# Running the first batch's gate selection and expert routing inside the attention ahead of each

## The chip, the cores and the metric

The kernel runs on one core of a Trainium2 chip, in one launch. The metric is the device time of that launch in microseconds (us), the median over several runs. Engines: TensorE (PE in the profile, PEld for its weight loads), VectorE (DVE), ScalarE (ACT), GpSimd (POOL) and SyncE (SP), which issues the DMAs. Each engine works through its own instructions in the order in which they are written, and semaphores order the engines among each other.

## The reference

The model is four layers, each a gated cross-attention and a gated feed-forward, on 4 batches of 512 tokens of width 128, all in float32. Two of the feed-forwards, cut to the part that matters here:

```python
def _L0_ffn_ref(x, Wq, Wkv, Ws, Wd, Wo):            # mixture of heads: 8 heads, 5 experts each, 3 kept
    ss = sigmoid(x @ Ws).reshape(b, t, H, E)
    sd = sigmoid(x @ Wd).reshape(b, t, H, E)
    ss_g, sd_g = ss * _topk_mask(ss, K), sd * _topk_mask(sd, K)
    q = einsum('bthed,bthe->bhtd', q5, sd_g)          # q5, k5, v5: projections of x by all 5 experts
    ...
def _L2_ffn_ref(hidden_states, router_weight, e_score_bias, ...):   # 32 experts, 6 per token, one shared
    routing_weights = softmax(xf @ router_weight.T)
    _, top_idx = top_k(routing_weights + e_score_bias, TOP_K)
    top_w = take_along_axis(routing_weights, top_idx); top_w = top_w / clip(top_w.sum(), NORM_MIN)
    combine = zeros((T, E)).at[arange(T)[:, None], top_idx].add(top_w)
    ...
x = x + tanh(g_xattn[0]) * _L0_xattn_ref(_layernorm(x), ctx, ctx, mask, ...)
x = x + tanh(g_ffn[0]) * _L0_ffn_ref(_layernorm(x), ...)
...
x = x + tanh(g_xattn[2]) * _L2_xattn_ref(_layernorm(x), ctx, ctx, ...)
x = x + tanh(g_ffn[2]) * _L2_ffn_ref(_layernorm(x), ...)
```

The layer norm of a token needs that token alone. So the selection of heads for batch 0 needs only batch 0's output of the attention ahead, and so does the routing.

## The kernel before

The tokens stay in SBUF as 16 tiles of 128 (`g.x`), four tiles a batch (`TPB`). Five stages follow each other, each in a `stage(nc)` that ends with a barrier over all engines: `first_attention`; `mixture_of_heads`; `middle` (second attention, its feed-forward, third attention); `mixture_and_last_layer`, the fused stage (32 experts, fourth attention, routing of the last layer); `run_experts`.

An attention is a software pipeline over tiles. `step(k, s)` in `first_attention`, and `pe_step`, `act_step`, `dve_step` and `pool_step` in `halved_attention` for the other two, work in step k on the scores of tile k, on the probabilities of tile k - 1 (ten transposes, then the product with the values) and on the output of tile k - 2 (transpose of `mixed`, product with `wo`, sum into x, statistics). Steps 16 and 17 only drain the pipeline. In `first_attention` step 16 VectorE also casts four constants (`ident_bf`, `ones_bf`, `in_front`, `pick`).

`mixture_of_heads` begins with the front of batch 0: `centre`, `normalise(0)` on ScalarE (four tiles), `turn_next(0)` (four transposes), `keep_next(0)`, `gate_logits(0)`, `sigmoids(0)`, and on VectorE 15 `gate_step`s that rank five sigmoids a head by comparisons and leave `gated`. The loop over 12 `parts` comes behind it: for a part, TensorE makes five products (512 columns, two passes each in float32) into `banks`; ScalarE and VectorE scale them by `gated` on the way out, and GpSimd adds them up. The front of batch b + 1 runs inside the loop of batch b: `normalise` at its start, the transposes behind part 1 (`NEXT_X`), the logits in part 2 (`NEXT_LOGITS`), the gate steps one per pair of heads later on.

`mixture_and_last_layer` begins in the same manner with batch 0: `normalise(0)` on VectorE, `turn_next(0)`, `keep_next(0)`, `route_logits(0)`, and `route(0, i)` for i from 0 to 16: softmax in two parts (`SOFT_1` = 2, `SOFT_2` = 3), best six (4 and 6), weights (7, 8, 12) and a split into three bf16 parts (14); then `turn_weights(0)` and `keep_weights(0)`. The loop over units comes behind it: per unit the products `ps_g` and `ps_u`, Silu, their product, times `ps_c` (the weight of the unit's experts, made from `comb_t`), and the product down. Unit 0 of each batch is the shared expert, which needs no weight. The routing of batch b + 1 runs inside the units of batch b.

## Time and profile before

| | us |
|---|---|
| median of 3 runs (1390.77 to 1396.63) | 1395.05 |
| the profiled execution | 1395.83 |
| its span, first to last instruction | 1394.0 |
| first attention, to the start of the head stage | 118.7 |
| mixture of heads and `middle`, to the start of the fused stage | 729.6 |
| fused stage, to the start of the experts | 327.4 |
| experts and output | 218.3 |

TensorE is busy for 1247.8 us of the span (90%), VectorE for 864.6 (62%), ScalarE for 701.8 (50%) and GpSimd for 636.7 (46%). The mean granted clock of TensorE is 0.947 of full speed. Matmuls are pipelined, so a busy TensorE isn't TensorE at its peak. The times of stages are those between their first instructions in the profiled execution; busy times of engines overlap.

### The profile page before, as it was taken

What the parts mean: (1) busy time and instruction counts of PE and PEld (TensorE: products, weight loads), DVE (VectorE), ACT (ScalarE), POOL (GpSimd) and SP (SyncE); (2) the same over time, 40 slices, a digit from 0 to 9 for tenths busy, and PEclk for the clock granted to TensorE, in tenths of its full rate; (3) what the DMA queues carried; (4) which work ended last, traced back from release to release, by engine and by line L of the source; (5) the groups of instructions that cost most, each with busy time, mean ns of one, the idle gap of its engine ahead of it and who ended that gap; (6) DMA issues with size and microseconds to landing.
All of it is one profiled execution on the core that took longest, in us unless ns stands there. A gap on an engine that the chain in (4) does not pass through costs nothing. (4 is left out here: it accounts for less than half of the span.)

```text
span 1394.0 us, 22585 instructions
## 1 busy us (share of the span) xinstructions
PE 1247.8 (90%) x7350; PEld 865.4 (62%) x7350; DVE 864.6 (62%) x1997; ACT 701.8 (50%) x1902; POOL 636.7 (46%) x733
## 2 busy tenths in 40 slices
PE   7997999999999999969999995999989851999995
PEld 5884467457547646748855883444434321999994
DVE  6884767776786776648746884667766330344444
ACT  4553467457547646737645672254545430444440
POOL 5651744772682597343311220002755764455550
PEclk9996999999999999979999996999999985999997
DMA  9950000000000000000000002000111002678857
GB/s 350 409 242 0 1 1 1 1 0 2 1 1 1 1 1 4 7 1 1 1 7 4 2 1 102 0 0 18 65 42 51 25 23 83 208 277 294 299 207 277
DMA packets 57107, 105.12 MB, mean 75 GB/s; under 512 B 20302, under 2 KB 38962, under 8 KB 56352
## 3 DMA queue, kind: packets, MB, share of 16 engines
q1 hardware_dynamic: 45984, 89.46, 17.6%
q0 software_dynamic: 8704, 13.17, 2.8%
q8 instruction: 60, 0.98, 0.3%
q10 hardware_dynamic: 2304, 1.05, 0.3%
q14 instruction: 55, 0.45, 0.1%
HBM read 72.52 MB, written 35.23 MB: 77 GB/s over the span
## 5 line engine op out<-in xcount | busy, mean ns | idle before, releaser
L1954 PE MATMUL moh_banks<-sb_moh_wp,moh_x_t 128*128 128x512 f32 x480 | 222.0, 605 | 4.5 <-ACT wide_space L2036 4.0
L2209 DVE TENSOR_TENSOR wide_space<-moh_banks,moh_gated 128x1024 f32<-128x1024 f32 x96 | 116.9, 1218 | 58.3 <-PE moh_banks L1954 46.2
L1954 PEld LDWEIGHTS moh_banks<-sb_moh_wp,moh_x_t 128*128 128x128 f32 x480 | 87.4, 192 | 98.2 <-issue 83.9
L1509 POOL DMA_INDIRECT buffers<-mx_rows,mx_slot_u x128 | 126.2, 986 | 41.6 <-issue 41.6
L1715 DVE TENSOR_TENSOR ex_hid<-ex_ps,ex_sil 128x480 f32<-128x480 f32 x64 | 42.1, 658 | 132.7 <-PE ex_ps L1635 111.1
L2036 ACT ACTIVATE wide_space<-moh_banks,moh_gated 128x64 f32<-128x64 f32 x384 | 83.6, 328 | 67.3 <-PE moh_banks L1954 41.6
L2199 DVE TENSOR_REDUCE moh_ntop<-moh_banks 128x1 f32<-128x512 f32 x120 | 77.1, 684 | 64.1 <-PE moh_banks L1892 63.8
L2261 POOL TENSOR_TENSOR moh_half<-moh_spread 128x640 f32<-128x640 f32 x32 | 50.3, 1584 | 134.3 <-DVE moh_spread L2191 134.3
L2045 ACT ACTIVATE moh_probs<-moh_banks,moh_ntop 128x512 f32<-128x512 f32 x120 | 81.6, 687 | 47.8 <-DVE moh_ntop L2199 47.8
L1264 ACT ACTIVATE mx_act_out<-mx_ps_g 128x512 f32<-128x512 f32 x80 | 47.8, 597 | 107.9 <-PE mx_ps_g L1140 104.1
L1746 POOL DMA_INDIRECT chosen<-ex_out,ex_rows x80 | 79.1, 988 | 31.5 <-POOL ex_pad_p L1744 18.9
L1635 PE MATMUL ex_ps<-ex_x_t,sb_moh_wp 128*128 128x160 f32 x576 | 88.4, 304 | 0.3 <-ACT ex_x_t L1670 0.3
L2283 POOL TENSOR_TENSOR moh_total<-moh_total,wide_space 128x512 f32<-128x512 f32 x64 | 84.3, 1317 | 7.4 <-POOL moh_total L2279 0.4
L1635 PEld LDWEIGHTS ex_ps<-ex_x_t,sb_moh_wp 128*128 128x128 f32 x576 | 81.8, 194 | 0.7 <-issue 0.7
L1470 DVE TENSOR_TENSOR mx_part<-mx_ps_u,mx_act_out 128x512 f32<-128x512 f32 x64 | 44.2, 690 | 59.7 <-PE mx_ps_u L1143 38.5
L1905 PE MATMUL moh_banks<-consts,moh_probs 128*128 128x128 f32 x512 | 70.1, 279 | 2.4 <-DVE wide_space L2209 1.6
L1140 PE MATMUL mx_ps_g<-mx_x_t,sb_moe_wg 128*128 128x512 f32 x136 | 70.9, 603 | 0.0
L1143 PE MATMUL mx_ps_u<-mx_x_t,sb_moe_wu 128*128 128x512 f32 x136 | 70.8, 602 | 0.0
L2064 ACT COPY moh_p_t<-moh_banks 128x512 f32<-128x512 f32 x128 | 68.7, 596 | 4.1 <-PE moh_banks L1905 4.1
L1905 PEld LDWEIGHTS moh_banks<-consts,moh_probs 128*128 128x128 f32 x512 | 54.8, 140 | 25.7 <-issue 21.4
L1892 PE MATMUL moh_banks<-moh_k_t,moh_q_t 64*128 64x256 f32 x480 | 68.9, 401 | 1.8 <-ACT moh_probs L2045 1.8
L1165 PE MATMUL mx_sum_t<-mx_hidden,sb_moe_wd 128*128 128x512 f32 x136 | 69.9, 595 | 0.0
(356 smaller groups left out, 2885.6 us busy)
## 6 DMA issues: line engine op xcount, KB each, us to landing
sb_moh_wp<-in_l_experts SPq DMA_DIRECT2D x48, 576.0 KB, 6.2
ex_w<-in_l_experts SPq DMA_DIRECT2D x16, 576.0 KB, 7.1
chosen<-zero_rows SPq DMA_DIRECT2D x16, 512.0 KB, 14.2
buffers<-no_tokens SPq DMA_DIRECT2D x10, 772.0 KB, 22.8
ex_rows<-buffers SPq DMA_DIRECT2D x16, 482.5 KB, 3.8
sb_moh_wp<-chosen SPq DMA_DIRECT2D x14, 512.0 KB, 8.6
sb_moh_wp<-in_moh_wp SPq DMA_DIRECT2D x1, 3840.0 KB, 19.3
l0x_v_bd<-in_l0x_v SPq DMA_DIRECT2D x4, 720.0 KB, 9.9
```

Of the source, the lines that this page charges most:

```text
L1140: nc.tensor.matmul(ps_g[s][:, :], wg[:, u, :], xs, start=True, stop=True).then_inc(gate_made, 1)
L1143: nc.tensor.matmul(ps_u[s][:, :], wu[:, u, :], xs, start=True, stop=True).then_inc(up_made, 1)
L1509: nc.gpsimd.indirect_dma_start(g.buffers[:, :], bass.IndirectOffsetOnAxis(ap=slot_u[:, s, j, k:k + 1], axis=0), rows[:, s, j, k, :], None, ...
L1635: last = nc.tensor.matmul(bank[s][:, c, :], w(e)[:, first + c, :], x_t[:, q % 2, i * CAP:(i + 1) * CAP], start=True, stop=True)
L1746: nc.gpsimd.indirect_dma_start(g.chosen[:, :], bass.IndirectOffsetOnAxis(ap=rows[:, q % RG, n, D:D + 1].bitcast(U32), axis=0), out[:, n, : ...
L1905: last = nc.tensor.transpose(turn_p[i % 2][:, c, :], probs[:, i % 4, c * P:(c + 1) * P], g.ident)
L1954: nc.tensor.matmul(banks[:, e, :], x_t[:, b % 2, j, :], w["moh_wp"][:, kind * ME + e, :], start=True, stop=True).then_inc(projected, 1)
L2036: last = nc.scalar.mul(prod[:, m % 2, 0, h * MD:(h + 1) * MD], banks[:, 0, h * MD:(h + 1) * MD], gated[:, j, 1 if kind == 0 else 0, h, 0:1])
L2045: nc.scalar.activation(probs[:, u % 4, :], score_bank(u)[:, :], ACT.Exp, bias=ntop[:, u % 4:u % 4 + 1], accum_out=sums[:, q, h:h + 1]).the ...
L2199: nc.vector.tensor_reduce(ntop[:, u % 4:u % 4 + 1], score_bank(u)[:, :], AX.X, ALU.max, negate=True).then_inc(topped, 1)
L2209: nc.vector.tensor_tensor(prod[:, s, e:e + width, :].rearrange("p e (h d) -> p e h d", h=MH), banks[:, e:e + width, :].rearrange("p e (h d ...
L2283: nc.gpsimd.tensor_tensor(dst, dst, prod[:, s, e, :], ALU.add).then_inc(summed, 1)
```

## The change

The front of batch 0 of the head stage moves into the first attention, and most of the routing of batch 0 of the fused stage moves into the third attention and behind the first products of the fused stage. The functions of both become helpers (`heads_front`, `router`) that a stage gets passed. The block-diagonal keys of the first attention and the tiles of the router lie in `wide_space` now, which is free at those times.

```diff
@@ first_attention, TensorE @@
+                if k == TILES:
+                    pe.wait_ge(added_mask, TILES * 3)
+                    front.turn_next(pe, 0, next_turn)
...
                         last = nc.tensor.transpose(ps_p[0:n, c, :], probs[:, 1 - s, c * P:c * P + n], g.ident)
...
+                if k == TILES:
+                    pe.wait_ge(g.loaded["moh"], g.count["moh"])
+                    front.gate_logits(pe, 0, next_turn)
                 if within(k - 2, TILES):
                     after(pe, m_kept, k - 1)
@@ first_attention, ScalarE @@
+                if k == TILES:
+                    front.keep_next(act, 0, next_turn)
...
                     nc.scalar.activation(rel[:, s, :], product, ACT.Relu).then_inc(relued, 1)
+                if k == TILES:
+                    front.sigmoids(act, 0, next_turn)
...
                     nc.scalar.activation(probs[:, s, :], probs[:, s, :], ACT.Exp, scale=scale).then_inc(exped, 1)
+                if TILES - TPB <= k < TILES:
+                    front.normalise(act, 0, k - (TILES - TPB))
@@ first_attention, VectorE @@
-                if k == TILES:
+                if k == TILES - TPB - 1:
+                    dve.wait_ge(rstd_made, TPB)
+                    front.centre_of(0, TPB)
+                if k == TILES - 2:
                     nc.vector.tensor_copy(g.ident_bf, g.ident)
...
+                if k == TILES:
+                    for i in range(GATE_STEPS):
+                        front.gate_step(dve, 0, i)
                 if within(k - 1, TILES):
                     dve.wait_ge(pv_made, k)
...
                 step(k, k % 2)
+            for i in range(GATE_STEPS, front.GATES):
+                front.gate_step(dve, 0, i)
@@ mixture_of_heads @@
-            turn_next(0)
-            gate_logits(0)
...
-            act.wait_ge(centred, 1)
-            normalise(0)
-            keep_next(0)
-            sigmoids(0)
...
-            for i in range(GATES):
-                gate_step(0, i)
+            front.centre_of(TPB, TILES)
@@ middle, TensorE @@
-            for k in range(1, TILES + 2):
+            for k in range(1, TILES):
                 second.pe(pe, k, k % 2)
+            routes.turn_next(pe, 0, spare)
+            second.pe(pe, TILES, TILES % 2)
+            pe.wait_ge(g.loaded["moe"], g.count["moe"])
+            routes.route_logits(pe, 0, spare)
+            second.pe(pe, TILES + 1, (TILES + 1) % 2)
@@ middle, ScalarE @@
+            routes.keep_next(act, 0, spare)
+            second.act(act, TILES, TILES % 2)
+            second.act(act, TILES + 1, (TILES + 1) % 2)
+            routes.exponentials(act, 0)
@@ middle, VectorE @@
+            dve.wait_ge(second.rstd_made, TPB)
+            routes.normalise(dve, 0)
+            second.dve(dve, TILES, TILES % 2)
+            routes.route(dve, 0, 2, spare)
+            second.dve(dve, TILES + 1, (TILES + 1) % 2)
+            for i in range(3, LATER):
+                routes.route(dve, 0, i, spare)
@@ mixture_and_last_layer @@
-            turn_next(0)
-            route_logits(0)
-            turn_weights(0)
             for k in range(UNITS + 1):
...
+                        if k == 1:
+                            first.turn_weights(pe, 0, side)
                         if u == 0:
                             pe.wait_ge(comb_kept, b + 1)
...
-            keep_next(0)
-            exponentials(0)
-            keep_weights(0)
...
+                    if k == 1:
+                        first.keep_weights(act, 0, side)
...
-            normalise(0)
-            for i in range(N):
-                route(0, i)
+            for i in range(LATER, N):
+                first.route(dve, 0, i, side)
@@ first_attention, and the module's constants @@
+        GATE_STEPS = 7
+LATER = 4
```

The moved functions are word for word those that the stages had, apart from the bank that they are handed, two waits of later batches that their callers now write, and the head stage's `normalise`, which does one tile per call. One of them:

```python
def turn_next(pe, b, bank):                      # heads_front
    pe.wait_ge(xn_made, (b + 1) * TPB)
    for j in range(TPB):
        last = nc.tensor.transpose(bank[:, j * P:(j + 1) * P], xn[:, j, :], g.ident)
    last.then_inc(x_moved, 1)
```

Where the instructions stand now (a semaphore that a later stage uses again is printed under its first name, such as `l0x_x_loaded2`). TensorE in step 16 of the first attention, from the last transpose of `mixed` but one to the output products, before:

```order
L222 MATMUL l0x_bank_b<-consts,l0x_mixed 128x128 [waits l0x_mixed_made]
L228 MATMUL l0x_ps_p<-consts,l0x_probs 128x128 [waits l0x_p_kept,l0x_exped]
L228 MATMUL l0x_ps_p<-consts,l0x_probs 128x128 x8
L228 MATMUL l0x_ps_p<-consts,l0x_probs 80x128
L238 MATMUL l0x_bank_a<-sb_l0x_wo,l0x_m_t 128x128 [waits l0x_relued,l0x_m_kept]
```

And after the change, at the same place, `moh_xn` and `moh_x_t` being the front's normalised and transposed tiles:

```order
L1856 MATMUL l0x_ps_s<-consts,moh_xn 128x128 [waits moh_xn_made,l0x_added_mask]
L1856 MATMUL l0x_ps_s<-consts,moh_xn 128x128 x3
L226 MATMUL l0x_bank_b<-consts,l0x_mixed 128x128 [waits l0x_mixed_made]
L232 MATMUL l0x_ps_p<-consts,l0x_probs 128x128 [waits l0x_p_kept,l0x_exped]
L232 MATMUL l0x_ps_p<-consts,l0x_probs 128x128 x8
L232 MATMUL l0x_ps_p<-consts,l0x_probs 80x128
L1866 MATMUL l0x_ps_s<-sb_moh_wg,moh_x_t 128x80 [waits moh_x_kept,loaded_moh]
L1866 MATMUL l0x_ps_s<-sb_moh_wg,moh_x_t 128x80 x3
L245 MATMUL l0x_bank_a<-sb_l0x_wo,l0x_m_t 128x128 [waits l0x_relued,l0x_m_kept]
```

Four transposes with a wait of their own now head the step, and four logit products stand ahead of the output product. VectorE from step 16 of the first attention on, after the change (before, the reciprocal stood right behind the statistics, and these gate steps behind the barrier):

```order
L368 BN_AGGR l0x_mv<-l0x_bn 128x2
L1890 TENSOR_TENSOR moh_above<-moh_sig 128x64x4 [waits moh_sig_made]
L1890 TENSOR_TENSOR moh_above<-moh_sig 128x64x3 [waits moh_gates]
L1890 TENSOR_TENSOR moh_above<-moh_sig 128x64x2 [waits moh_gates]
L1890 TENSOR_TENSOR moh_above<-moh_sig 128x64 [waits moh_gates]
L1892 MEMSET moh_rank 128x64 [waits moh_gates]
L1894 TENSOR_TENSOR moh_rank<-consts,moh_above 128x64x4 [waits moh_gates]
L1898 TENSOR_TENSOR moh_rank<-moh_rank,moh_above 128x64x3 [waits moh_gates]
L374 RECIPROCAL l0x_inv<-l0x_bank_b 128x16 [waits l0x_pv_made]
```

Seven gate steps stand between the statistics of tile 14 and the reciprocal of tile 15; the other eight follow the statistics of tile 15. TensorE at the end of the third attention and the start of the fused stage, after the change (`wide_space` here holds the router's tiles; before, lines 1042, 1048 and 1056, the same three groups, stood together between the branch and the first product of unit 0):

```order
L994 MATMUL mid_banks<-sb_moe_router,wide_space 128x32 [waits l0x_x_loaded2,loaded_moe]
L994 MATMUL mid_banks<-sb_moe_router,wide_space 128x32 x3
L553 MATMUL mid_banks<-consts,mid_mixed 128x128 [waits l2x_mixed_made,l2x_p_kept]
L570 MATMUL mid_banks<-sb_l2x_wo,mid_m_t 128x128 [waits l2x_taken_out,l2x_m_kept]
L90 UNCONDITIONAL_BRANCH
L1213 UNCONDITIONAL_BRANCH [waits barrier_Pool_Activation_PE_DVE_SP_release]
L1296 MATMUL mx_ps_g<-wide_space,sb_moe_wg 128x512 [waits l0x_x_loaded2,loaded_l3,loaded_moe]
L1299 MATMUL mx_ps_u<-wide_space,sb_moe_wu 128x512
L1296 MATMUL mx_ps_g<-wide_space,sb_moe_wg 128x512
L1299 MATMUL mx_ps_u<-wide_space,sb_moe_wu 128x512
L1002 MATMUL mx_side<-ident_bf,wide_space 96x128 [waits l0x_k_loaded2]
```

The router's logits stand ahead of the last `mixed` transpose of the attention, and the fused stage begins with the products of units 0 and 1; the transposes of the weights come behind those.

## Rows read from the trace of the kernel before

**Rows 1.** Stretches: window, length, busy us per engine (instructions), granted clock, DMA share, GB/s.

```profile
106.00:110.00 4.00, 4.00 (x23) 3.98 (x22) 1.81 (x6) 1.91 (x6) 0.20 (x1) 0.57 0.00 0
...
134.00:138.00 4.00, 4.00 (x7) 1.56 (x6) 1.36 (x2) 1.34 (x7) 2.53 (x3) 0.59 0.00 0
```

**Rows 2.** Order of time, end of first attention: start, us, engine, line, operation; idle before.

```profile
94.57 0.27 ACT L265 COPY l0x_x_t<-l0x_bank_a 128x128 f32<-128x128 f32 x1 [0.85 <-PE l0x_bank_a L219]
...
105.37 0.21 DVE L335 CAST ident_bf<-consts 128x128 bf16<-128x128 f32 x1
...
105.51 0.33 PE L222 MATMUL l0x_bank_b<-consts,l0x_mixed 128*128 128x128 f32 x1 [0.68 <-DVE l0x_mixed L358]
...
105.78 1.22 DVE L339 CAST pick<-l0x_pick_f 96x2048 bf16<-96x2048 f32 x1
...
105.83 1.33 PEld L228 LDWEIGHTS l0x_ps_p<-consts,l0x_probs 128*128 128x128 f32 x10 [0.18 <-ACT l0x_probs L289]
...
108.25 4.34 PE L252 MATMUL l0x_bank_b<-l0x_v_bd,l0x_p_t 128*128 128x144 f32 x20
...
116.39 0.18 DVE L352 BATCH_NORM_AGGREGATE l0x_mv<-l0x_bn 128x2 f32<-128x6 f32 x1
...
116.92 0.55 POOL L398 TENSOR_TENSOR norm<-norm,consts 128x1 f32<-128x1 f32 x1
```

**Rows 3.** The same view, start of the head stage.

```profile
118.72 0.18 DVE L2240 SCALAR_TENSOR_TENSOR moh_centre<-norm 128x16 f32<-128x16 f32 x1 [2.15 <-PEq L94]
...
120.72 1.08 PE L1858 MATMUL moh_turn<-consts,moh_xn 128*128 128x128 f32 x4 [5.40 <-ACT moh_xn L2023]
...
122.45 1.28 ACT L2051 ACT_TABLE_LOAD   x1
...
122.48 2.00 PE L1864 MATMUL moh_turn<-sb_moh_wg,moh_x_t 128*128 128x80 f32 x8 [0.68 <-ACT moh_x_t L2029]
...
124.27 5.86 PE L1954 MATMUL moh_banks<-sb_moh_wp,moh_x_t 128*128 128x512 f32 x10
...
124.99 1.50 DVE L2148 TENSOR_TENSOR moh_above<-moh_sig 128x256 f32<-128x256 f32 x4 [6.09 <-ACT moh_sig L2051]
...
130.11 0.49 DVE L2164 SCALAR_TENSOR_TENSOR moh_gated<-moh_rank,moh_sig 128x320 f32<-128x320 f32 x1
...
138.53 0.60 PE L1858 MATMUL moh_turn<-consts,moh_xn 128*128 128x128 f32 x4
...
141.53 4.93 PE L1954 MATMUL moh_banks<-sb_moh_wp,moh_x_t 128*128 128x512 f32 x11
```

**Rows 4.** The same view, TensorE in step 16 of the third attention.

```profile
838.39 0.30 PE L532 MATMUL mid_banks<-consts,mid_mixed 128*128 128x128 f32 x1 [0.77 <-DVE mid_mixed L643]
...
840.14 2.43 PE L564 MATMUL mid_banks<-mid_v_space,mid_p_t 128*128 128x144 f32 x20
```

**Rows 5.** The same view, start of the fused stage.

```profile
848.35 1.11 DVE L1300 TENSOR_SCALAR mx_xn<-x,norm 128x128 f32<-128x128 f32 x4
...
851.37 1.91 PE L1048 MATMUL mx_side<-sb_moe_router,mx_x_t 128*128 128x32 f32 x8 [0.68 <-ACT mx_x_t L1178]
...
855.58 0.19 DVE L1321 MAX8 mx_best<-mx_score 128x8 f32<-128x32 f32 x1
...
862.75 0.66 PE L1056 MATMUL mx_side<-ident_bf,mx_split 128*96 128x128 bf16 x4 [9.46 <-DVE mx_split L1345]
...
863.20 2.02 PE L1140 MATMUL mx_ps_g<-mx_x_t,sb_moe_wg 128*128 128x512 f32 x2
...
864.05 1.28 ACT L1264 ACT_TABLE_LOAD   x1
...
865.34 0.60 ACT L1264 ACTIVATE mx_act_out<-mx_ps_g 128x512 f32<-128x512 f32 x1
...
868.93 0.38 PE L1148 MATMUL mx_ps_c<-mx_comb_t,pick 96*128 96x512 bf16 x1
...
870.45 1.02 PE L1140 MATMUL mx_ps_g<-mx_x_t,sb_moe_wg 128*128 128x512 f32 x2
```

More of the change, by code:

```diff
@@ L103, in new, with first_attention @@
     return [semaphore(nc, ctx, n) for n in names.split()]
-def first_attention(nc, g, scale, gate, arrays):
+def first_attention(nc, g, scale, gate, arrays, front, k_bd):
     w = g.w
@@ L908, in mixture_and_last_layer @@
+def mixture_and_last_layer(nc, g, gate, ctx_gate, last_gate, first):
     E, N, PAIRS, S = E2, M2U, E2 // 2, F3 // P
@@ L1758, in mixture_of_heads @@
+def mixture_of_heads(nc, g, gate, wide_space, laid, front):
     NPROJ = 3 * ME
@@ L1773, in sem @@
             return semaphore(nc, ctx, f"moh_{n}")
[L1775 to L1782 removed]
+        x_t, gated, kept = front.x_t, front.gated, front.kept
+        x_moved, x_kept, sig_made, gates, scaled = front.x_moved, front.x_kept, front.sig_made, front.gates, front.scaled
         prod = wide_space.rearrange("p (s e w) -> p s e w", s=2, e=ME)
@@ L2018, in _ @@
         def _(act):
-            def normalise(b):
-                after(act, x_moved, b)
-                for j in range(TPB):
-                    t = b * TPB + j
-                    nc.scalar.activation(xn[:, j, :], g.x[:, t, :], ACT.Identity, scale=g.norm[:, t, 1:2],
-                                         bias=centre[:, t:t + 1]).then_inc(xn_made, 1)
-            def keep_next(b):
-                act.wait_ge(x_moved, b + 1)
-                after(act, projected, (b - 1) * PARTS * ME)
-                nc.scalar.copy(x_t[:, b % 2, :, :], turn[:, :].rearrange("p (j t) -> p j t", j=TPB)).then_inc(x_kept, 1)
             def scale_heads(b, m):
@@ L2046, in exponents @@
                                      accum_out=sums[:, q, h:h + 1]).then_inc(exped, 1)
-            def sigmoids(b):
-                act.wait_ge(logits, b + 1)
-                after(act, gates, b * GATES)
-                nc.scalar.activation(sig[:, :, :, :, :].rearrange("p j s h e -> p (j s h e)"), turn[:, 0:TPB * 80],
-                                     ACT.Sigmoid).then_inc(sig_made, 1)
             def keep_z(t, bank):
@@ L2081, in body @@
                 if more:
-                    normalise(b + 1)
+                    for j in range(TPB):
+                        front.normalise(act, b + 1, j)
                 act.wait_ge(gates, (b + 1) * GATES)
```

427 lines of the change are left out of this document (238 added, 189 removed).

## Prediction

> **What bounds the kernel now.** I read the busy time by stage and the granted clock first, then, for each of the two places that the diff touches, every engine's instructions in order of time with what each waited for. The chain that ended last only reaches back into the expert stage, so it says nothing on these places; I follow them myself. TensorE is the engine that the rest waits for in all stages. At two stage borders it stands nearly idle: from the end of the first cross-attention to the start of the head projections, and from the end of the third cross-attention to the first products of the fused stage.
>
> *First border.* The attention's last probability product is issued at 108.25 and takes 4.34 us because the clock is low there [rows 1, 2]; the last statistics end at 116.57, the root on GpSimd at 117.47, and the next stage starts at 118.72 [rows 2, 3]. Then comes one serial chain: centre, four normalisations, four transposes at 120.72, the table load, the gate logits at 122.48, the first projections at 124.27, fifteen gate steps from 124.99 to 130.60 [rows 3]. Projections of part 0 fill all five banks by 130.13, and TensorE waits for the last gate step; that wait lets the clock fall once more, to a granted 0.59 in 134 to 138 [rows 1]. My mark for this border is the transposes of the second batch at 138.53 [rows 3]: in both kernels they follow the projections of parts 0 and 1, and from there on the work and its order are the same.
>
> *Second border.* TensorE begins step 16 of the third attention at 838.39, after 0.77 us of waiting for the mixed tile [rows 4]. The fused stage starts at 848.35 with four normalisations (1.11 us), then transposes, logits at 851.37 (1.91 us), then a row of VectorE operations up to 862.75, while TensorE does nothing from 853.28 on [rows 5]. My mark here is the gate product of unit 2 at 870.45 [rows 5].
>
> **The change part by part, first border.** What is saved: the chain between the stage start and the first projection, 118.72 to 124.27, or 5.55 us; and the wait of the products for the gates. After the change the projections of parts 0 and 1 run through: 5.86 us for the first ten passes with the low clock at their start, and ten more at 0.45 us (4.93 us for eleven) [rows 3], together 10.4 us; up to 1.6 us more if the clock rises later than it did there, which is what the low stretch cost in 134 to 138 (4 us at 0.59) [rows 1]. I take 11.1 from the stage start to the mark, where it was 138.53 - 118.72 = 19.81.
>
> What is paid, in the attention's last steps:
> - The four casts, 105.37 to 107.00, that stood where VectorE was idle in step 16 move to step 14, ahead of work that step 15 needs. Price between 0 and 1.6 us [rows 2]; TensorE works through step 15 back to back and VectorE has gaps, so I take 0.7.
> - Step 16 of TensorE now starts with the transposes of the front. They wait for the fourth normalisation, which ScalarE does only behind the exponential of tile 15. The probability transposes began at 105.83, 0.18 us behind that exponential [rows 2]. Now one normalisation (a quarter of 118.90 to 120.72, about 0.46), the four transposes (1.08 us at the low clock, 0.60 at the full one [rows 3]) and a handover of some 0.3 stand ahead: 1.8 us, or 1.3 at the full clock. Queued behind them are the transposes of the mixed tile and of the probabilities, and ScalarE waits for those.
> - The gate logits stand between those transposes and the probability product. They take 1.8 to 2.0 us at the low clock [rows 3], half of it at the full one. Nothing covers them: 1.8.
> - Seven gate steps stand on VectorE ahead of the reciprocal of tile 15. Their sigmoid comes behind the table load (1.28), which sits behind the rectified output; logits end plus two output products (1.1), the copy (0.3), the load, then 0.51 to the first step and seven steps at 0.37 (fifteen took 5.61) is about 5.8 us, against 5.4 for the output products and the probability product at the low clock [rows 2, 3]: 0.5 late.
> - The eight other steps come behind the last statistics: 8 x 0.37 = 3.0, where the root took until 117.47, 0.9 behind 116.57 [rows 2]: 2.1.
>
> The sum is 6.9 at the low clock throughout. If the clock stays up through step 16 the terms are 0.7 + 1.3 + 1.0, the transposes and the probability product gain back some 2.9, the gate steps then come 2.4 behind the product, and the tail of 2.1 stays: 4.6. The rows have the clock low in 106 to 110, after a wait of 0.7 us at TensorE [rows 1, 2]; the new wait is over a microsecond, so it falls again, but perhaps later. I take 5.7. The stage starts at 124.4, the mark stands at 135.5, and the gain is 3.0 us (0.9 to 4.9).
>
> The casts, the centre in step 11 and the first three normalisations cost nothing further: ScalarE waits 0.85 us for TensorE's transposes behind each exponential [rows 2]. Without that gap each normalisation would cost its 0.46. No DMA moves, and no instruction of GpSimd.
>
> The load's row ends at 865.33 in the fused stage and the activation starts at 865.34, so a switch costs 1.28 us [rows 3, 5]. The Trainium skill (ScalarE: Activation LUTs, section What ACT_TABLE_LOAD costs) has about 1283 ns for the load and about 1380 ns of drain, 2.66 us for each switch to another set. The row agrees with the first figure and not with the second. By the page the sigmoid inside the attention, and the reciprocal behind it, would come up to 1.4 us later; the sum below would be 7.3 us and the time 1387.8.
>
> **The change part by part, second border.** What is saved: the stage now begins with the matmuls of units 0 and 1, which took 5.73 us from 863.20 to 868.93 [rows 5], beside VectorE's remaining routing, 855.58 to 862.75, or 7.2 us. Then the transposes of the weights (0.66), their copy (0.6) and the handovers: the weight product stands at 8.6 from the start, and 1.5 later (868.93 to 870.45 [rows 5]) the mark: 10.1. TensorE waits some 1.3 us for the split and again for the copy; as at 130, the clock may fall for it, and that cost 1.6. I take 1.3 of it, up to 3.4 for two such stretches: 11.4 from the start to the mark, where it was 870.45 - 848.35 = 22.1.
>
> What is paid, in the third attention's last steps:
> - VectorE normalises behind the mixed tile that let TensorE go on at 838.39: 1.11 us more, so the four transposes start at 839.5 and end at 840.1 to 840.6, where the next transposes stood at 838.39 [rows 4, 5]: 1.7 to 2.2. Behind them queue the step's transposes, ScalarE's copies and the probability product.
> - TensorE's wait grows from 0.77 to 1.9 us [rows 4]. If the clock falls for it, the probability product takes 4.34 as in the first attention and not 2.43, and the probability transposes 0.7 more, half of their 1.33 [rows 2, 4]: 0 to 2.6.
> - The router logits (1.91, half of it at the full clock) stand ahead of the last mixed tile, which is there 0.6 after the product: 0.3 to 1.3 [rows 5]. Two softmax operations wait for them on VectorE, and the sum into x of tile 15 behind these; that sum needs the last output product, which stands behind the logits too, so they cost nothing more. If it did not, they would cost their 0.7.
> - Four softmax operations behind the last statistics, about half of 853.28 to 855.58 [rows 5], 1.2, against 0.9 for the root: 0.3.
>
> Sum 2.3 at the full clock, 6.4 at the low one; the wait is well over what sufficed at 105, so I take 5.0. The stage starts at 853.35, the mark stands at 864.75, the gain is 5.7 us (2.2 to 9.7). Behind it the last table load, DMAs and scatters keep their order, and move along.
>
> **The sum.** 3.0 + 5.7 = 8.7 us (3.1 to 14.6). The profiled execution took 1395.83 us, 0.78 over the median of 1395.05: 1387.1 against 1395.83, or 1386.4 against the median. 0.5%, about what a measurement can tell from no change here, is 7.0 us: faster means below 1388.1.
>
> **The rivals.**
> *The wait only changes place.* Everything inserted stands in order on the engine that was waited for, and both last steps run wholly at the low clock, with a second fall in the fused stage. For it: 106 to 110 at 0.57 [rows 1], after one short wait. Gain 0.9 + 2.2 = 3.1: 1392.0. A gain of 2 to 7 us is this case: 0.30.
> *Both last steps stay at the full clock.* 4.9 + 9.7 = 14.6: 1380.5. Against it: a wait of 0.7 us was enough at 105. Over 12 us: 0.12.
> *The change buys nothing,* since the serial work is as long inside the attention as outside it: 1395. Against it: VectorE's and ScalarE's gaps hold most of it. 0.03.
> *Slower: the head stage starts at the low clock and stays there.* TensorE comes to the projections straight from the border. A part's ten passes take 0.45 us each at the full clock (2.4 GHz) [rows 3] and twice that at the low one (1.2 GHz), 4.5 us more a part. Two more low parts eat the gain of 8.7; with four it is 18.0 - 8.7 = 9.3 slower, 1404.4. For it: the clock did fall again within part 1 [rows 1]. Against it: it fell for a wait, and that wait goes. 0.05.
>
> **How the numbers follow.** Forecast, a gain of 7 to 12 us: 0.50. Faster by over 0.5% is the forecast and the full-clock case, 0.62; within 0.5% the changed-place case and no gain, 0.33; slower 0.05. The range goes from 1379.5 to 1393.5: the two ends of the sum, 1380.5 and 1392.0, and one to one and a half for the spread of runs; no gain, the slower case and some of the tails, 0.2 in all, stay out.
>
> **What would show it.** First border: four casts in step 14 and the third mask sum of step 15 late by 0.7; front transposes at about 107, TensorE idle ahead of them; the reciprocal of tile 15 near 117; stage start 124.4; first scaled products about 5 us behind it; no fall of the clock in part 1. Second border: front transposes 1.9 us behind the preceding product, a probability product of 2.4 or 4.3 us, stage start about 5.0 behind the old one when the first border's gain is taken off, the weight transposes 7.2 us into the stage. Wrong I am if a stage start moves by more than 7 us, if the time from start to mark isn't about 11 at each border, or if a later stage gives back what its first mark gained.

## The result and the profile after

| | before | after |
|---|---|---|
| median, first comparison (5 runs each) | 1393.71 | 1382.92 (1381.30 to 1387.32) |
| ratio, 95% interval | | 0.9923 (0.9907 to 0.9938) |
| median, second comparison (11 and 6 runs) | 1395.08 | 1383.21 (1382.40 to 1387.87) |
| ratio, 95% interval | | 0.9927 (0.9909 to 0.9946) |
| first profiled execution, its span | 1395.83, 1394.0 | 1387.32, 1385.5 |

The change makes the kernel 10 to 11 us faster (1393.71 - 1382.92 = 10.8; 0.0073 of 1395.08 = 10.2), where 8.7 was forecast. Of the changed kernel's 11 runs nine lie from 1381.3 to 1383.5 and two at 1387.3 and 1387.9; its first trace, read here, is of one of these two.

To set the two traces side by side one needs a common origin, since the first attention of the changed kernel's trace is late as a whole, by 0.56 us at step 8. (Step 8 stands at 60.03 to 60.45 in the three traces of before and at 60.23 to 61.67 in the eleven of kernels with the keys in `wide_space`. In nine of those TensorE's first scores wait for the load of the keys, 0.45 to 1.62 us, and in one of the three, 0.56 us. Whether the new place costs this, no run separates.) I take the start of the probability product of step 8 in the first attention, and for the second border that of step 15 in the third. These, and a few neighbours of [rows 2, 4], in the trace of the kernel before, in order of time (start, us, engine, line, operation; idle before):

```profile
60.03 2.32 PE L252 MATMUL l0x_bank_b<-l0x_v_bd,l0x_p_t 128*128 128x144 f32 x20
...
102.51 2.32 PE L252 MATMUL l0x_bank_b<-l0x_v_bd,l0x_p_t 128*128 128x144 f32 x20
...
112.63 0.26 DVE L355 RECIPROCAL l0x_inv<-l0x_bank_b 128x16 f32<-128x16 f32 x1 [2.93 <-PE l0x_bank_b L252]
...
703.90 2.43 PE L564 MATMUL mid_banks<-sb_moh_wp,mid_p_t 128*128 128x144 f32 x20
...
835.19 2.43 PE L564 MATMUL mid_banks<-mid_v_space,mid_p_t 128*128 128x144 f32 x20
...
843.34 0.30 PE L532 MATMUL mid_banks<-consts,mid_mixed 128*128 128x128 f32 x1 [0.77 <-DVE mid_mixed L643]
```

TensorE in the first trace of the changed kernel, the same view; the mark of the first border is the row at 135.78, that of the second the row at 861.67:

```profile
60.59 2.32 PE L259 MATMUL l0x_bank_b<-l0x_v_bd,l0x_p_t 128*128 128x144 f32 x20
...
103.88 2.32 PE L259 MATMUL l0x_bank_b<-l0x_v_bd,l0x_p_t 128*128 128x144 f32 x20
107.68 0.63 PE L1856 MATMUL l0x_ps_s<-consts,moh_xn 128*128 128x128 f32 x4 [1.47 <-ACT moh_xn L1851]
...
108.25 1.90 PE L232 MATMUL l0x_ps_p<-consts,l0x_probs 128*128 128x128 f32 x10
109.94 1.84 PE L1866 MATMUL l0x_ps_s<-sb_moh_wg,moh_x_t 128*128 128x80 f32 x8
...
112.33 2.33 PE L259 MATMUL l0x_bank_b<-l0x_v_bd,l0x_p_t 128*128 128x144 f32 x20
...
125.08 10.86 PE L2098 MATMUL moh_banks<-sb_moh_wp,moh_x_t 128*128 128x512 f32 x20 [5.31 <-PEq L94]
135.78 0.60 PE L1856 MATMUL moh_turn<-consts,moh_xn 128*128 128x128 f32 x4
...
700.12 4.51 PE L585 MATMUL mid_banks<-sb_moh_wp,mid_p_t 128*128 128x144 f32 x20
...
833.63 2.43 PE L585 MATMUL mid_banks<-mid_v_space,mid_p_t 128*128 128x144 f32 x20
837.76 0.66 PE L988 MATMUL mid_banks<-consts,wide_space 128*128 128x128 f32 x4 [1.70 <-DVE wide_space L1027]
...
838.36 1.14 PE L561 MATMUL mid_banks<-consts,mid_probs 128*128 128x128 f32 x8
...
840.41 4.50 PE L585 MATMUL mid_banks<-mid_v_space,mid_p_t 128*128 128x144 f32 x20
844.75 1.89 PE L994 MATMUL mid_banks<-sb_moe_router,wide_space 128*128 128x32 f32 x8
846.45 0.45 PE L553 MATMUL mid_banks<-consts,mid_mixed 128*128 128x128 f32 x1
...
859.05 0.42 PE L1002 MATMUL mx_side<-ident_bf,wide_space 128*96 128x128 bf16 x4 [1.29 <-DVE wide_space L1072]
...
861.67 1.02 PE L1296 MATMUL mx_ps_g<-wide_space,sb_moe_wg 128*128 128x512 f32 x2
```

VectorE and ScalarE of the same trace, where the stages start (124.94 and 851.86) and where the gate steps hold the reciprocal:

```profile
112.82 1.28 ACT L1872 ACT_TABLE_LOAD   x1
114.11 0.44 ACT L1872 ACTIVATE moh_sig<-l0x_ps_s 128x320 f32<-128x320 f32 x1
...
116.81 0.36 DVE L1898 TENSOR_TENSOR moh_rank<-moh_rank,moh_above 128x192 f32<-128x192 f32 x1
117.09 0.25 DVE L374 RECIPROCAL l0x_inv<-l0x_bank_b 128x16 f32<-128x16 f32 x1
...
124.94 0.17 DVE L1845 SCALAR_TENSOR_TENSOR moh_centre<-norm 128x12 f32<-128x12 f32 x1 [1.05 <-PEq L94]
...
851.86 0.09 DVE L1425 MEMSET mx_before<- 128x32 uint32 x1 [1.47 <-PEq L94]
```

The granted clock (the column before the last two) in stretches of the same trace; the first number is the window:

```profile
109.00:112.00 3.00, 3.00 (x16) 2.98 (x15) 0.00 (x0) 1.49 (x5) 0.00 (x0) 0.50 0.00 0
112.00:115.00 3.00, 2.65 (x24) 2.55 (x22) 1.24 (x6) 2.00 (x3) 0.74 (x2) 0.98 0.00 0
...
840.00:856.00 16.00, 11.74 (x39) 8.60 (x38) 7.44 (x42) 3.69 (x9) 1.58 (x5) 0.50 0.20 68
857.00:868.00 11.00, 9.03 (x35) 4.68 (x34) 6.61 (x20) 5.76 (x8) 0.00 (x0) 1.00 0.46 188
```

From these rows each step of the prediction gets its measured size. First border, from step 8: the stage starts 124.94 - 60.59 = 64.35 behind it, before 118.72 - 60.03 = 58.69 [rows 3]. What was paid is 5.66 (the forecast column has the terms at the low clock, with the full clock's where they differ):

| term, first border | forecast | measured |
|---|---|---|
| casts: product of step 15, 43.29 against 42.48 behind step 8 | 0.7 | 0.81 |
| hold of the probability transposes, 47.66 against 45.80 [rows 2], less the casts | 1.8 (1.3 at full clock) | 1.05 |
| logits, 109.94 to 111.57, and 0.13 more for the transposes ahead | 1.8 (1.0) | 1.76 |
| output products, and probability product 2.33 against 4.34 [rows 2] | 0 (-2.9, transposes included) | -2.11 |
| reciprocal behind the product's end (114.66), 2.43 against 0.04 | 0.5 (2.4) | 2.39 |
| reciprocal to stage start, 7.85 against 6.09 | 2.1 | 1.76 |
| sum | 5.7, taken between 6.9 and 4.6 | 5.66 |

From the start to the mark it takes 10.84 (forecast 11.1, before 19.81), so the border gains 8.97 - 5.66 = 3.31 (forecast 3.0). Second border, from step 15: the start moves from 13.16 to 18.23, by 5.07 (forecast 5.0): 1.39 for the hold (forecast 1.7 to 2.2; the probability transposes stand 4.73 behind, before 838.53 - 835.19 = 3.34), 2.51 for the low clock (0 to 2.6; 0.44 ahead of the product, and the product 4.50 against 2.43 [rows 4]), 0.77 for the logits (0.3 to 1.3; 846.45 is 1.54 behind the product's end, 843.34 was 0.77), 0.40 at the end (0.3). From the start to the mark it takes 9.81 where 11.4 was forecast and 22.1 was: the gain is 7.22, forecast 5.7.

These two would give 10.5. The spans differ by 8.5: besides the 0.56 us ahead of step 8, 1.2 were lost between the first mark and step 15 of the third attention (697.85 us against 696.66) and 0.3 behind the second mark, where nothing was changed. One place there alone gave 2.3 back: step 16 of the second attention has the same instructions in both traces, and its product took 2.43 us at 703.90 before and 4.51 at 700.12 now. This leads to what the experiments are about: the clock.

### The profile page after: what moved, and what is told of

Read it like the earlier page. It is cut to its first block and busy times, and to the rows that moved or that the text cites. A ratio compares the mean times of both kernels' runs of the same rounds, so it can differ in the third digit from the quotient of the medians.

```text
span 1385.5 us, 22601 instructions
## 1 busy us (share of the span) xinstructions
PE 1249.2 (90%) x7350; PEld 867.6 (63%) x7350; DVE 864.9 (62%) x1998; ACT 701.2 (51%) x1902; POOL 636.9 (46%) x733
## 3 DMA queue, kind: packets, MB, share of 16 engines
q10 hardware_dynamic: 2304, 1.05, 0.3%
HBM read 72.52 MB, written 35.23 MB: 78 GB/s over the span
## 5 line engine op out<-in xcount | busy, mean ns | idle before, releaser
L1296 PE MATMUL mx_ps_g<-wide_space,sb_moe_wg 128*128 128x512 f32 x136 | 70.8, 602 | 3.9 <-PEq L94 3.9
L680 POOL TENSOR_TENSOR norm<-mid_a_mv,consts 128x2 f32<-128x2 f32 x32 | 6.2, 194 | 141.0 <-DVE mid_a_mv L658 141.0
L1299 PE MATMUL mx_ps_u<-wide_space,sb_moe_wu 128*128 128x512 f32 x136 | 70.8, 602 | 0.0
```

What stands on the lines that cost most here:

```text
L1296: nc.tensor.matmul(ps_g[s][:, :], wg[:, u, :], xs, start=True, stop=True).then_inc(gate_made, 1)
L1299: nc.tensor.matmul(ps_u[s][:, :], wu[:, u, :], xs, start=True, stop=True).then_inc(up_made, 1)
```

## The experiments

The theory at first (S): the gain is the sum of two separate borders, with the sizes above. Its rivals: one border carries it all (P); a saved wait comes back elsewhere (W); shifts of a microsecond move the clock's falls (C). With the first results came a question of its own, whether those falls belong to the kernel at all (V says that they vary between executions of the same instructions, D that they are fixed).

**The two parts alone.** One kernel drops the calls of `routes` in `middle` and puts turn, logits, softmax and the rest back to the head of the fused stage; the other drops the calls of `front` in `first_attention`, puts them back to the head stage and the casts to step 16.

> Edit: the heads part alone; the routing of the fused stage's first batch stands at the head of the fused stage again. Theory S (the gain is the sum of two separate borders, each the saved chain less what the attention's last steps pay; the trace of the changed kernel has 3.3 us for the first border, 138.53 against 135.78 less the 0.56 us that it was late from the start, and 7.2 us for the second): 3.3 faster than before, 1390.4 us, stage start of the heads at about 124.9, mark at 135.8, and the fused stage as before: 22.1 us from its start to the gate product of unit 2. Rival P (the second border carries everything, and the first border's gain is lost again in the head stage or behind it): no difference to before, 1393.7.

> Edit: the routing part alone; the head selection of the first batch opens the head stage again, the four casts stand in step 16 again. Theory S: 7.2 faster than before, 1386.5 us; the fused stage starts 5.1 later after the same attention and needs 9.8 us to the gate product of unit 2 where it was 22.1; no fall of the clock between the two. Rival P: all of the gain is here, 1383. By the prediction as it was written (a second fall of the clock for 1.3 us, gain 5.7) 1388.0.

The routing alone: 1385.73, ratio 0.9940 (0.9927 to 0.9953), 8.4 us (6.6 to 10.2), as S has it. The heads alone: 1393.78 in 12 runs, ratio 1.0001 (0.9990 to 1.0012), as P has it, though its trace had gained 4.1 us of span. The trace of the routing alone shows how unsteady the old border is: it has that border unchanged, and the mark stood 75.12 behind step 8, not 78.50. Half of the difference came ahead of the stage start (57.01 against 58.69, with a probability product of 2.97 and not 4.34), half behind it (18.11 against 19.81 from start to mark), where the second fall of the clock at 134 [rows 1] was missing. The two parts alone add up to some 8.4 us, both together have 10.2 to 10.8; the intervals overlap.

**The same kernels traced again.** Before twice, changed once, heads alone once.

> The kernel before once more, for a second trace of it. Question: does the second fall of the clock in the first border (133.9 to 137.3, in the wait for the gates), on which the saved 3 us of the prediction's first border rest, belong to the old kernel, or does it come and go? The run with the routing alone had the old first border without it: 75.1 us from the probability product of step 8 to the mark, where the first trace of the kernel before had 78.5. Theory V (the clock's falls vary from run to run at the same instructions, and each is worth 1 to 3 us): this trace has 75 or 78.5, and one of the other borders differs as well. Rival D (the falls are fixed by the instruction order): 78.5 to within 0.3, and every border as in the first trace.

> The changed kernel once more, timed beside the kernels that build on it. Theory V: its borders come out otherwise than in its first trace in at least one place; the probability product of the third attention's step 16 takes 2.43 us (clock up, as in the runs with the casts back and with the late gate steps) or 4.50 (as in its first trace); the median is within 1.5 us of 1382.9. Rival D (fixed by the instruction order): 4.50 again, stage starts 64.3 us behind the probability product of step 8 and 18.2 behind that of step 15 of the third attention.

> The heads part alone once more, for a second trace. Its first trace gained 4.1 us of span while its twelve times gained nothing (ratio 1.0001, 0.9990 to 1.0012). Theory V (the clock's falls come and go, and the traced execution was the fastest of the twelve): this trace has a fall in the border (mark 75.2 us behind the probability product of step 8, as in the first trace of the changed kernel, where it was 73.0) or one more in the later stages, and ends at a span of 1392 or more. Rival L (a loss that belongs to the kernel, behind the trace's end or around it): span 1390 again with a time that is 1394 or more.

> The kernel before a third time, for its first border: from the probability product of step 8 to the mark 78.5 us in the first trace (with the second fall of the clock), 75.3 in the second (without), 75.1 in the trace with the routing alone (without). Theory V: one of these two values; if 75, the fall on which the prediction's saving rested stood in one of four traces. Rival: 78.5, and it is as frequent as not.

| trace | step 8 to stage start | step 8 to mark | step 15 to second mark | span |
|---|---|---|---|---|
| before, first | 58.69 | 78.50 | 35.26 | 1394.0 |
| before, second | 57.22 | 75.34 | 35.23 | 1393.6 |
| before, third | 55.20 | 73.33 | 35.31 | 1389.8 |
| routing alone | 57.01 | 75.12 | 28.04 | 1384.7 |
| heads alone, first | 62.60 | 73.04 | 35.38 | 1389.9 |
| heads alone, second | 64.18 | 74.39 | 35.38 | 1390.9 |
| after, first | 64.35 | 75.19 | 28.04 | 1385.5 |
| after, second | 62.57 | 73.10 | 25.23 | 1380.6 |
| longer wait (last experiment; first border as in after) | 64.36 | 75.28 | altered | altered |

TensorE in the first border of before, at its wait for the gates. In the first trace the clock falls behind it and ten passes take 6.25 us:

```profile
132.44 6.25 PE L1954 MATMUL moh_banks<-sb_moh_wp,moh_x_t 128*128 128x512 f32 x10 [2.30 <-ACT wide_space L2036]
```

In the second trace the wait is there, a little shorter, the fall isn't, and ten passes take 4.56:

```profile
131.38 4.56 PE L1954 MATMUL moh_banks<-sb_moh_wp,moh_x_t 128*128 128x512 f32 x10 [2.06 <-ACT wide_space L2036]
135.77 0.60 PE L1858 MATMUL moh_turn<-consts,moh_xn 128*128 128x128 f32 x4
```

In its third trace the fall in step 16 is missing too (4.34 in the first trace [rows 2]):

```profile
107.85 2.33 PE L252 MATMUL l0x_bank_b<-l0x_v_bd,l0x_p_t 128*128 128x144 f32 x20
...
133.78 0.60 PE L1858 MATMUL moh_turn<-consts,moh_xn 128*128 128x128 f32 x4
```

And TensorE in the second trace of after, logits and probability products of both last steps:

```profile
110.42 1.02 PE L1866 MATMUL l0x_ps_s<-sb_moh_wg,moh_x_t 128*128 128x80 f32 x8
...
134.77 0.60 PE L1856 MATMUL moh_turn<-consts,moh_xn 128*128 128x128 f32 x4
...
835.97 0.66 PE L988 MATMUL mid_banks<-consts,wide_space 128*128 128x128 f32 x4 [1.70 <-DVE wide_space L1027]
...
838.31 2.43 PE L585 MATMUL mid_banks<-mid_v_space,mid_p_t 128*128 128x144 f32 x20
...
857.07 1.02 PE L1296 MATMUL mx_ps_g<-wide_space,sb_moe_wg 128*128 128x512 f32 x2
```

D is refuted. The same wait of 1.70 us stands ahead of a product of 4.50 in one trace of after and of 2.43 in the other. In all, seven traces have this wait of 1.70 us there, and the product took 4.50 in three of them and 2.43 in four; what decides it in one execution no run shows. One fall is worth 1.8 us in the first border (64.35 against 62.57) and 2.8 in the second (28.04 against 25.23). The old border's 78.50 against 75.34 holds two differences: 1.5 us ahead of the stage start (58.69 against 57.22, with a product of 4.34 against 2.39), and only 1.7 for the second fall (19.81 against 18.12 from start to mark). That second fall need not be chance alone: the wait ahead of it was the longest, 2.30 us, against 2.06 and 1.22 in the two other traces of before and 1.56 with the routing alone. The old border averages 75.57 over its four traces, the new one 74.20 over five: 1.4 us, and the twelve times of the heads alone leave room for 1.4 at most. The routing has 7.2 or 10.0. The second trace of the heads alone has a fall in the border (74.39), as V wanted, but ends at 1390.9 and not above 1392, so where the other runs of its twelve lose the rest isn't settled.

The Trainium skill (TensorE: Matmul & The Clock Gate, Part 1) says of the clock's rise that its point varies from run to run of one kernel. The traces here show the same for falls, with 4.50 against 2.43.

**The casts back in step 16.** `if k == TILES - 2:` ahead of the four casts becomes `if k == TILES:`.

> Edit: the changed kernel with the four casts of VectorE in step 16 again, where it now idles for 6 us (106.83 to 112.83) until the rectified output of tile 14. Theory S: the casts in step 14 cost 0.76 us (the probability product of step 15 stood 0.56 late in step 14 and 1.37 late behind them), and in step 16 they cost nothing: 1382.1 us against 1382.9, TensorE not idle ahead of the mixed tile's transposes of step 15. Rival C (clock): TensorE's wait of 0.59 us at 101.66 goes and the fall of the clock at 108.9 moves with it, by more than the casts are worth: 1381 or 1385.

> The changed kernel with the four casts in step 16 once more, for a second trace: its first trace had the casts' 0.8 us (probability product of step 15 42.5 us behind that of step 8, where the changed kernel has 43.3) and a fall of the clock in the front transposes that gave it back (stage start 63.3 behind, against 64.3 and 62.6 in the two traces of the changed kernel); its times are not below the changed kernel's (1385.8 against 1382.9 and 1383.2). Theory V: the 42.5 again, and another outcome of the clock in the border or behind it, time 1382 to 1388. Rival K (the casts in step 16 cost something there that the first trace doesn't show): the reciprocal of tile 15 or the first gate step late again by more than the clock explains.

1385.82, ratio 0.9946 (0.9934 to 0.9958), no faster than the changed kernel. The product of step 15 stands 42.48 behind step 8 in both traces, so the casts' 0.8 us is real, but the transposes behind it ran at the low clock in both, and the stage starts at 63.3, between the changed kernel's two values. TensorE in step 16, first trace:

```profile
106.67 1.08 PE L1856 MATMUL l0x_ps_s<-consts,moh_xn 128*128 128x128 f32 x4 [1.47 <-ACT moh_xn L1851]
...
111.10 2.33 PE L259 MATMUL l0x_bank_b<-l0x_v_bd,l0x_p_t 128*128 128x144 f32 x20
```

So C, in this place: with the clock up and the casts away it would have been 62.57 - 0.81 = 61.76, and 1.6 us of that were lost again. The rows show no delay of K's kind (the reciprocal stands 55.48 and 55.46 behind step 8, 56.50 and 54.86 in after). The median lies 2 to 3 us above the changed kernel's, the second execution took 1383.44, and whether the kernels differ is not settled.

**The gate steps later.**

```diff
-                if k == TILES:
-                    for i in range(GATE_STEPS):
-                        front.gate_step(dve, 0, i)
                 if within(k - 1, TILES):
                     dve.wait_ge(pv_made, k)
...
+                if k == TILES:
+                    for i in range(front.EARLY):
+                        front.gate_step(dve, 0, i)
...
-            for i in range(GATE_STEPS, front.GATES):
-                front.gate_step(dve, 0, i)
@@ heads_front @@
+    own.EARLY = 6
@@ mixture_of_heads, VectorE @@
             front.centre_of(TPB, TILES)
+            for i in range(front.EARLY, GATES):
+                front.gate_step(dve, 0, i)
```

> Edit: no gate step ahead of the reciprocal of tile 15; six stand behind the mixed tile of tile 15, where VectorE waits 2.46 us for the rectified output, and nine open the head stage. Theory S: the seven steps held the reciprocal 2.39 us (117.09, the product was done at 114.66) and the eight at the end held the stage start 1.76: the stage starts at 120.8 and not at 124.94, the nine steps end some 3.6 us into the stage, before the first five projections do (5.0), the mark comes 10.8 behind the start: 4.1 faster, 1378.8 us. Rival W (the wait changes place): the products wait for the nine steps with all banks full, TensorE idles in part 1, the clock falls there as it did before the change, and start to mark grows from 10.8 to 13 or more: 1381 or slower.

1380.71, ratio 0.9903 (0.9888 to 0.9918). VectorE in its trace (reciprocal, stage start, last gate step, first scaled products):

```profile
115.38 0.26 DVE L370 RECIPROCAL l0x_inv<-l0x_bank_b 128x16 f32<-128x16 f32 x1 [0.95 <-PE l0x_bank_b L258]
...
121.33 0.17 DVE L1843 SCALAR_TENSOR_TENSOR moh_centre<-norm 128x12 f32<-128x12 f32 x1 [2.15 <-PEq L94]
...
124.30 0.49 DVE L1904 SCALAR_TENSOR_TENSOR moh_gated<-moh_rank,moh_sig 128x320 f32<-128x320 f32 x1
126.92 1.23 DVE L2292 TENSOR_TENSOR wide_space<-moh_banks,moh_gated 128x1024 f32<-128x1024 f32 x1 [2.12 <-PE moh_banks L2096]
```

The stage starts 121.33 - 61.27 = 60.06 behind step 8, 4.29 earlier than in the first trace of after, as S priced it. (In both the clock was low through the logits, 1.84 us each; against the second trace it is 2.51.) W fails: the gates are done at 124.79, and VectorE's scaled products wait 2.12 us for TensorE's projections, not for the gates. The mark stands at 71.38, 3.8 and 1.7 ahead of the two traces of after. Of the 4.1 the times show 2 to 3, with intervals that overlap; the trace lost 2 us between the second attention's end and the third's step 15 to a longer low stretch around 750, in code that is the same.

**Three moves, and all of them.** The first adds to the late gate steps the casts in step 16 and this:

```diff
             turn_probs(8, CHUNKS)
+        if behind:
+            behind()
...
-            routes.turn_next(pe, 0, spare)
-            second.pe(pe, TILES, TILES % 2)
+            second.pe(pe, TILES, TILES % 2, lambda: routes.turn_next(pe, 0, spare))
...
-            routes.keep_next(act, 0, spare)
             second.act(act, TILES, TILES % 2)
+            routes.keep_next(act, 0, spare)
```

The second does the same in the first attention (front transposes behind the probability transposes, `keep_next` behind the copies of the probabilities, logits behind the probability product), with 3 and 12 gate steps.

> Edit: the changed kernel with the gate steps as in the run with late gate steps (six behind the mixed tile of tile 15, nine at the head stage's start), the four casts in step 16 again, and the four transposes of the routing behind the probability transposes of step 16 of the third attention instead of ahead of the mixed tile's (their copy then stands behind the copies of the probabilities on ScalarE). Theory S: 4.1 for the gate steps, 0.8 for the casts, and of the 1.42 us that the probability transposes of step 16 stood behind the normalisations and front transposes about 1.1 come back (four transposes of 0.11 remain ahead of the product): 6.0 faster than the changed kernel, 1376.9 us. Rival C (clock): with the wait at TensorE down from 1.70 to 0.77 us nothing changes in the clock's falls, or they land on a wider stretch: 1379 or slower.

> Edit: as the run with three moves, and in step 16 of the first attention the front transposes stand behind the probability transposes, the gate logits behind the probability product, and the copy of the front behind the copies of the probabilities; three gate steps behind the mixed tile of tile 15 and twelve at the head stage's start. Theory S: the hold of 1.05 us and the logits' 1.6 us ahead of the product go; 0.4 us for the transposes and 0.3 to 1.3 for the logits ahead of the last mixed tile's transposes come in their place; the twelve gate steps end some 4.7 us into the head stage, just ahead of the first five projections: 1.5 faster than three moves, 1375.4 us. Rival W: the gate steps are now late for the products (sigmoid behind the logits, twelve steps of 0.37), TensorE waits in part 1: 1377 or slower.

Three moves: 1378.99, ratio 0.9887 (0.9869 to 0.9905), 4.2 faster than the changed kernel and 2 us short of S. S counted from the first trace of after; from the second, the marks come 2.4 and 2.3 earlier (73.10 - 70.71, 25.23 - 22.93). All moved: 1373.55, ratio 0.9853 (0.9834 to 0.9871), 9.7 faster than the changed kernel in the same comparison and clear of its interval. With three moves TensorE's wait in the third attention's step 16 is 0.77 again, and the border takes 22.93 (25.23 and 28.04 in after):

```profile
832.57 0.30 PE L550 MATMUL mid_banks<-consts,mid_mixed 128*128 128x128 f32 x1 [0.77 <-DVE mid_mixed L663]
...
834.46 2.33 PE L584 MATMUL mid_banks<-mid_v_space,mid_p_t 128*128 128x144 f32 x20
```

Its trace also lost time where nothing was changed: a longer stretch at the low clock at the third attention's start (the window view of the same trace), some 2 us, and another near 1027 (granted clock 0.72 in 1025 to 1031), some 1.8.

```profile
746.00:754.00 8.00, 6.90 (x33) 5.71 (x33) 5.55 (x17) 5.11 (x11) 1.86 (x3) 0.57 0.00 0
```

All moved, TensorE in the first border; no wait over 0.67 us up to the last output product, and the clock stays up through step 16:

```profile
106.56 0.33 PE L222 MATMUL l0x_bank_b<-consts,l0x_mixed 128*128 128x128 f32 x1 [0.67 <-DVE l0x_mixed L373]
...
108.92 2.33 PE L255 MATMUL l0x_bank_b<-l0x_v_bd,l0x_p_t 128*128 128x144 f32 x20
111.09 1.10 PE L1865 MATMUL l0x_ps_s<-sb_moh_wg,moh_x_t 128*128 128x80 f32 x8
...
112.87 0.49 PE L241 MATMUL l0x_bank_a<-sb_l0x_wo,l0x_m_t 128*128 128x128 f32 x2 [0.57 <-ACT l0x_m_t L275]
```

Its stage starts 55.90 behind step 8, 8.45 ahead of the first trace of after, and the mark stands at 67.13. The step from three moves to all was expected to bring 1.5 and brought 5.4 in the medians; in the first border 3.3 to 3.6 of it are to be seen (59.24 to 55.90, 70.71 to 67.13), in the second none (22.93 and 23.11); where the rest comes from is not settled.

**A longer wait in the fused stage.** The disputed 1.3 us of the prediction, by a wait made 3 us longer.

```diff
+            for i in range(3 if b == 0 else 0):
+                nc.vector.tensor_tensor(hit[:, :, :, :], ...).then_inc(longer, 1)
+                dve.wait_ge(longer, i + 1)
             link(dve, b, nc.vector.tensor_tensor(hit[:, :, :, :], ...))
```

> Edit: in the first batch's routing VectorE writes the table of hits four times instead of once (the same values, 0.96 us and a handover each), so that the split, and TensorE's transposes of the weights that wait for it, come 3.0 us later. Question: the prediction took 1.3 us (0 to 3.4) for a fall of the clock in this wait; the traces of the changed routing show none, with waits of 0.5 to 2.0 us for the split and 0.7 for the copy. Theory N (the clock stays up through this wait, the term is nothing): from the fused stage's start to the gate product of unit 2 9.8 + 3.0 = 12.8 us, the passes of unit 2 at 0.43 each. Rival F (a longer wait lets it fall, so the term was right for a slower routing): 12.8 + 1.6 = 14.4 or more, or the passes behind the mark at 0.86 each.

F (a longer wait lets the clock fall) holds: the transposes of the weights now wait 4.28 us, the clock falls behind them (window view, 864 to 867 at 0.53), and from the stage start at 852.97 the mark takes 14.23.

```profile
863.14 0.42 PE L1003 MATMUL mx_side<-ident_bf,wide_space 128*96 128x128 bf16 x4 [4.28 <-DVE wide_space L1077]
...
867.20 1.21 PE L1301 MATMUL mx_ps_g<-wide_space,sb_moe_wg 128*128 128x512 f32 x2
```

```profile
864.00:867.00 3.00, 2.76 (x7) 1.78 (x8) 2.00 (x4) 0.77 (x2) 0.00 (x0) 0.53 0.00 0
```

Without a fall it would be 9.8 + 3.0 = 12.8, so the fall costs 1.4 here. In all eight other traces with the changed routing the wait was 0.5 to 2.0 us and the clock stayed up.

## Why the prediction came out as it did

- *Forecast, a gain of 7 to 12 us.* It came: 10.8 and 10.2. That the number was met is in part luck: the two steps behind it that missed, the second fall in the fused stage and the first border's saving, missed in opposite directions.
- *What the attention pays, 5.7 and 5.0.* The sums are 5.66 and 5.07 in the first trace. Single terms are off by up to 2.1 us either way (the product -2.11 for 0, the reciprocal 2.39 for 0.5), so that the sums agree this closely is luck too. Both forecasts were choices between a low and a full clock, on the argument that a wait of 0.7 us had sufficed for a fall at 105 and the new ones are longer. That argument does not hold: behind the same 0.68 us the third trace of before has no fall, and behind 1.47 and 1.70 us the second trace of after has none in either product. There the attention pays 3.88 (62.57 - 58.69) and 2.25 (15.41 - 13.16), near the ends that I had worked out for the full clock, 4.6 and 2.3; set against the other old starts (55.20 to 57.22), 62.57 is 5.4 to 7.4 later.
- *"I take 1.3 of it", for a second fall in the fused stage.* This step failed. The clock didn't fall in that wait, 9.81 and 9.82 from start to mark; the longer wait shows that such a fall exists, costs 1.4, and belongs to a slower routing. It is 1.3 of the 1.5 us by which the forecast of the second border, 5.7, fell short of 7.2; with the clock up in step 16 the gain is 10.0, just outside my end of 9.7.
- *The saved 8.7 us from start to mark in the first border.* The size was right against the trace that I had (8.97), and that trace was the wrong measure twice over. The second fall, on which 1.7 us of the saving rested, stood in one of four traces of the old border (19.81 from start to mark against 18.11 to 18.13). And its low clock in step 16 made the price look small, as its stage started at 58.69 and the others' at 55.20 to 57.22. Between traces the border gains 1.4 on average where 3.0 was forecast, and the heads alone show nothing that the measurement can tell from no change.
- *The rivals.* "Both last steps stay at the full clock" had 0.12 and is what the second trace of after shows (span 1380.6). Nine of the 11 runs of after share its time and its mean granted clock (0.954 to 0.956; the two others have 0.949), so the usual execution is likely this case and not the forecast's middle, though only this one of the nine was traced. "The wait only changes place" (0.30) is the heads alone. The head stage that stays at the low clock didn't occur: the 20 passes of parts 0 and 1 took 10.2 to 10.9 us in the four traces of after and of the heads alone.
- *Later stages.* The prediction's "move along" holds for the work, not for the clock: 2.3 us were given back at 700 in the first trace, in unchanged code, and 1.2, all taken together, between the two borders. That a later stage gives back what a mark gained was one of my own signs of being wrong.
- *The table load.* The sigmoid starts at 114.11, 1.29 behind the start of the load at 112.82, as in the fused stage before (1.29) [rows 5]. The Trainium skill (ScalarE: Activation LUTs, section What ACT_TABLE_LOAD costs) has 2.66 us for a switch with its drain; by that the sigmoid would have started at 115.5, and the trace doesn't agree.

## What to carry to other kernels

Work that is moved under another stage's last steps is best tried behind that stage's own instructions on the engine that the rest waits for, and behind its last tile on the others. In this kernel the same instructions placed so (all moved, with the casts back in step 16 and twelve gate steps in the head stage) brought 21.5 us (1395.08 - 1373.55), where the change as made brought 10 to 11; how much each single move brought is not separated. Before a stall in one trace is counted as saved, a second trace of the same kernel should show it. Here a single fall of the clock was worth 1.4 to 2.8 us and came and went.

## What was not expected of the hardware

- The granted clock of TensorE fell, or didn't, at the same instructions behind the same wait: the product took 4.50 or 2.43 behind a wait of 1.70 us (after, two traces). In the first attention's step 16 of before, behind 0.68 us each time, one trace had the clock low through the product (4.34), one only through the transposes ahead of it (2.39 for them, 2.39 for the product), and one not at all (1.31 and 2.33).
- The head stage starts 1.05 us behind VectorE's last instruction when that ends last (after), and 2.15 behind it when GpSimd's root, 0.9 us later, does (before and with late gate steps). So eight gate steps behind the last statistics cost 1.76 and not their 3.0.
